# A graph, attention and MLP block: normed rows spread out, openings reordered, residual additions moved

**Trace summary.** The page is one execution under the profiler, slowest core; times in us unless marked ns, Lnnn a source line. Parts: engine busy times, 40 slices in busy tenths (PEclk is TensorE's granted clock), DMA queues, the critical chain, the costliest instruction groups (busy, mean ns, idle before and its releaser), DMA issues.

```text
span 1826.2 us, 32233 instructions
## 1 busy us (share of the span) xinstructions
PE 1648.5 (90%) x10735; PEld 1374.6 (75%) x10735; DVE 1110.7 (61%) x2291; ACT 711.2 (39%) x1346; POOL 849.3 (47%) x815
## 2 busy tenths in 40 slices
PE   1899988976899999999999999899999996899998
PEld 1788756755777888778878887788788774797896
DVE  7778768875556445654554566665456598683332
ACT  1223211115665445556555552465555552220010
POOL 3213001102487658584545456166566587283440
PEclk9899999988999999999999999899999997999999
DMA  3101000011031100030000000000000002121111
GB/s 116 35 7 47 13 1 29 18 43 56 12 125 39 38 19 6 1 131 13 13 12 13 7 1 29 18 13 11 9 7 12 2 18 69 40 75 35 47 35 56
DMA packets 24790, 58.08 MB, mean 32 GB/s; under 512 B 2537, under 2 KB 4805, under 8 KB 24013
## 3 DMA queue, kind: packets, MB, share of 16 engines
q1 hardware_dynamic: 24650, 56.18, 9.3%
HBM read 44.87 MB, written 11.30 MB: 31 GB/s over the span
## 4 chain that ended last, share of the span: by engine, by line
PE 71%; DVE 10%; issue 6%; POOL 4%; ACT 4%; DVEq 2%; DMA 2%; SPq 0%; POOLq 0%; ACTq 0%
PE ps L2292 13%; PE ps L2408 11%; PE ps L2477 8%; PE ps L2389 6%; PE ps L2076 5%; PE ps L2350 5%; PE ps L2393 5%; PE ps L2506 5%; PE ps L2213 2%; PE ps L2420 2%; PE ps L2089 2%; PE ps L2431 2%; ACT p_raw L1385 2%; DVE max_part L1815 1%; DMA tok_a<-in_x 1%
## 5 line engine op out<-in xcount | busy, mean ns | idle before, releaser
L1815 DVE TENSOR_REDUCE max_part<-ps 125x2 f32<-125x500 f32 x520 | 327.8, 674 | 203.8 <-PE ps L2350 179.4
L1385 ACT ACTIVATE p_raw<-ps 125x500 f32<-125x500 f32 x520 | 297.2, 586 | 276.9 <-PE ps L2393 266.3
L1093 POOL TENSOR_TENSOR p_sum<-p_sum,p_raw 125x500 f32<-125x500 f32 (+1 forms) x200 | 221.5, 1107 | 222.5 <-ACT p_raw L1385 216.0
L2408 PE MATMUL ps<-p_raw,v_rows 125*64 125x250 f32 x2080 | 247.3, 379 | 0.0
L1095 POOL TENSOR_TENSOR p_sum<-p_sum,p_raw 125x500 f32<-125x500 f32 (+1 forms) x200 | 217.2, 1086 | 15.7
L2408 PEld LDWEIGHTS ps<-p_raw,v_rows 125*64 125x64 f32 x2080 | 142.9, 137 | 72.9 <-issue 3.6
L1655 DVE TENSOR_SCALAR onehot<-iota_h,win_key,key_t 125x320 f16 x453 | 176.6, 390 | 0.5 <-issue 0.5
L2350 PE MATMUL ps<-k_both_a,q_both_a 128*125 128x250 f32 x520 | 143.9, 293 | 23.2 <-issue 9.1
L2389 PE MATMUL ps<-q_both_a,k_both_a 128*125 128x250 f32 x520 | 154.4, 317 | 9.6 <-issue 5.5
L2292 PE MATMUL ps<-xa_hi,w_hi 128*128 128x418 f32 (+1 forms) x448 | 149.8, 334 | 14.5 <-POOL w_lo L958 9.1
L1654 DVE TENSOR_SCALAR onehot<-iota_h,low_t 125x125 f16 x453 | 128.5, 284 | 47.4 <-issue 26.3
(11 more groups left out here) (398 smaller groups left out, 3776.0 us busy)
## 6 DMA issues: line engine op xcount, KB each, us to landing
w_raw<-in_w_mlp SPq DMA_DIRECT2D x32, 256.0 KB, 2.6
w_raw<-in_w_gps SPq DMA_DIRECT2D x16, 256.0 KB, 2.5
w_raw<-in_w_tp SPq DMA_DIRECT2D x16, 256.0 KB, 2.5
w_raw<-in_w_sp SPq DMA_DIRECT2D x12, 256.0 KB, 2.6
w_raw<-in_w_cr SPq DMA_DIRECT2D x12, 256.0 KB, 2.6
d_xt<-xb_hi SPq DMA_DIRECT2D x1, 2508.0 KB, 9.4
d_xt<-xb_lo SPq DMA_DIRECT2D x1, 2508.0 KB, 15.0
xa_hi<-d_xt SPq DMA_DIRECT2D x1, 2508.0 KB, 9.6
```

The costliest lines, as they stand in the source:

```text
L1093: pool.tensor_tensor(total, total, halves[0], ALU.add).then_inc(s_add, 1)
L1385: act.activation(p_raw[:, g % PR, :], ps[0:TOK, g % 2, 0:4 * TOK], ACT.Exp, scale=SCALE).then_inc(s_exp, 1)
L1815: dve.tensor_reduce(part[:, y, :, j], ps[0:TOK, bank, 0:4 * TOK].rearrange("p (h k) -> p h k", h=2), AX.X, ALU.max)\
L2408: ins = pe.matmul(ps[r, bank, 0:2 * TOK], v_rows[:, n % 2, kt, h, :], p_raw[:, (g - 1 + h) % PR, cols], start=(b == 0 and x == 0), stop=last)
```

**Old kernel.**

- median of 3 runs: 1829.27 us
- the profiled execution's own time: 1828.18 us
- its span: 1826.2 us
- PE busy: 1648.5 us (90%)
- DVE busy: 1110.7 us (61%)
- ACT busy: 711.2 us (39%)
- POOL busy: 849.3 us (47%)
- mean granted TensorE clock: 0.968
- chain that ended last, by engine: PE 71%, DVE 10%, issue 6%, POOL 4%, ACT 4%

**Reference program.**

```python
xn = layernorm(x)
x  = x + relu(xn @ W_self.T + mean_over_neighbours(xn) @ W_neigh.T + b) + linear_attention(xn)
x1 = x
x  = layernorm(x1)         # the normed rows: what the second layer gets
# second layer, 8 heads of 64, experts chosen by a router:
spatial  = attention(layernorm(x) * w_s + b_s)         # passes 0..3
temporal = xt + causal_attention(xt)                   # passes 4..7
fused    = cross_attention(spatial, temporal)          # passes 8..11
x  = x + fused
h2 = layernorm(x) * w_m + b_m
x  = x + gelu(h2 @ mlp_w1.T + mlp_b1) @ mlp_w2.T + mlp_b2
result = x1 + x
```

**Patch.** Three things are moved; no arithmetic is added or dropped. In the openings all ten maxima stand ahead of the second query block, and the turned values ahead of the rows of maxima and the first scores. The ten normed rows come one in each step from the fifth step of the last pass's fourth query block on, instead of two in each step from the sixth step of the fifth. The loads of x1, its additions on GpSimd and the additions of the bias on VectorE move from the first MLP layer's first two quarters to beside the second layer's first quarter.

```diff
--- before.py
+++ after.py
@@ -203,9 +203,8 @@
 
 
 OPENING = {n: [("K", n, 0), ("K", n, 1), ("K", n, 2), ("Q", n, 0), ("V", n, 0), ("V", n, 1)] + maxima(n, 0)[0:3] + [("V", n, 2)] + maxima(n, 0)[3:6]
-           + [("Q", n, 1)] + maxima(n, 0)[6:] + [("R", n, 0)] + value_turns(n)
+           + maxima(n, 0)[6:] + [("Q", n, 1)] + value_turns(n) + [("R", n, 0)]
            for n in (0, 8)}
-TURNS_BEHIND = 3
 OPEN_BANK = {("K", 0): 3, ("K", 1): 0, ("K", 2): 1, ("Q", 0): 2, ("V", 0): 3, ("V", 1): 0, ("V", 2): 1, ("Q", 1): 2}
 COST = {"K": 2.3, "V": 2.3, "Q": 1.4, "M": 0.24, "R": 0.2, "T": 0.7, "F": 3.0}
 LINEAR = "KVQF"
@@ -387,7 +386,7 @@
         if first:
             steps += [("J", 0), ("J", 1)]
         opened = OPENING[STEP[first][0]]
-        steps += opened[:-TURNS_BEHIND] + [("S", first + x) for x in range(LEAD)] + opened[-TURNS_BEHIND:]
+        steps += opened + [("S", first + x) for x in range(LEAD)]
         for g in range(first, end):
             if g + LEAD < end:
                 steps.append(("S", g + LEAD))
@@ -763,7 +762,7 @@
         TR_BANK = (6, 7, 4, 1)
         X_BANK = (6, 7, 0, 1)
         FIRST_ROWS = NT - 1
-        XN_AT = {FIRST[11, 4] + 5 + x: (2 * x, 2 * x + 1) for x in range(NT // 2)}
+        XN_AT = {FIRST[11, 3] + 4 + x: (x,) for x in range(NT)}
         XB_AT = {3 + 3 * x: x for x in range(2 * FB)}
 
         BIAS = [(sp_vecs, 0), (tp_vecs, 0), (vecs, V_CIN)]
@@ -907,16 +906,13 @@
             for x in range(2):
                 sp.dma_start(x1_back[:, 2 * x:2 * x + 2, :], d_x1[:, 2 * x:2 * x + 2, :]).then_inc(s_x1_back[x], 16)
             mlp_weights(3)
-            for n in range(3, 8):
-                if n < 7:
-                    mlp_weights(n + 1)
-                if n < 6:
-                    x = n - 1
-                    sp.wait_ge(s_base, 2 * (x - 1))
-                    sp.dma_start(x1_back[:, x % 2 * 2:x % 2 * 2 + 2, :], d_x1[:, 2 * x:2 * x + 2, :])\
-                        .then_inc(s_x1_back[x % 2], 16)
-            for n in range(8, len(MLP_BLOCKS)):
+            for n in range(4, len(MLP_BLOCKS)):
                 mlp_weights(n)
+                if n == block_no("down", 0, 3) + 1:
+                    for x in range(2, NT // 2):
+                        sp.wait_ge(s_base, 2 * (x - 1))
+                        sp.dma_start(x1_back[:, x % 2 * 2:x % 2 * 2 + 2, :], d_x1[:, 2 * x:2 * x + 2, :])\
+                            .then_inc(s_x1_back[x % 2], 16)
             out_dram = out.rearrange("(t p) d -> p t d", p=TOK)
             for t in range(0, NT, 2):
                 sp.wait_ge(s_acc, 3 * NT + t + 2)
@@ -1147,14 +1143,15 @@
                 span = slice(t0 * TOK, (t0 + nt) * TOK)
                 pool.wait_ge(s_bend, m + 1)
                 pool.tensor_copy(h2_hi[:, m % FB, span], bend[:, m % 4, 0:nt * TOK]).then_inc(s_h2_hi, 1)
-            for n in range(3, 8):
+            first_down = block_no("down", 0, 3) + 1
+            for n in range(3, first_down):
                 split_mlp(n)
-                for t in (2 * n - 6, 2 * n - 5):
-                    x = t // 2
-                    pool.wait_ge(s_x1_back[x % 2], 16 * (x // 2 + 1))
-                    pool.wait_ge(s_z, t + 1)
-                    pool.tensor_tensor(tok_x[:, t, :], tok_x[:, t, :], x1_back[:, t % 4, :], ALU.add).then_inc(s_base, 1)
-            for n in range(8, len(MLP_BLOCKS)):
+            for t in range(NT):
+                x = t // 2
+                pool.wait_ge(s_x1_back[x % 2], 16 * (x // 2 + 1))
+                pool.wait_ge(s_z, t + 1)
+                pool.tensor_tensor(tok_x[:, t, :], tok_x[:, t, :], x1_back[:, t % 4, :], ALU.add).then_inc(s_base, 1)
+            for n in range(first_down, len(MLP_BLOCKS)):
                 split_mlp(n)
 
 
@@ -1443,12 +1440,12 @@
                 value_feat(n, 1)
                 value_feat(n, 2)
                 query_hi(n, 1)
+                for b in range(3):
+                    value_hi(n, b)
                 row_in(n, 0)
                 query_copy(n, 1)
                 for x in range(LEAD):
                     exponent(first + x)
-                for b in range(3):
-                    value_hi(n, b)
                 for g in range(first, end):
                     if g + LEAD < end:
                         exponent(g + LEAD)
@@ -1902,11 +1899,9 @@
                 for p in range(3):
                     key_lo(n, p)
                 query_lo(n, 0)
-                for task in largest[:6]:
+                for task in largest:
                     maximum(*task[1:])
                 query_lo(n, 1)
-                for task in largest[6:]:
-                    maximum(*task[1:])
                 for g in range(first, end):
                     if STEP[g][0] in SHARED and STEP[g][3] == 1:
                         add_second_head(g)
@@ -2012,16 +2007,14 @@
                         dve.wait_ge(s_hid_hi, q + 1)
                         dve.tensor_tensor(hid_lo[i % 2][:, r, :], mlp_tmp[:, q % 2, :], f32(hid_hi[i % 2][:, r, :]),
                                           ALU.subtract).then_inc(s_hid, 1)
-                        for t in (2 * q - 4, 2 * q - 3):
-                            if 0 <= t < NT:
-                                dve.wait_ge(s_ld_down, 16)
-                                dve.wait_ge(s_base, t + 1)
-                                dve.tensor_tensor(tok_x[:, t, :], tok_x[:, t, :], bias_down[:, :], ALU.add).then_inc(s_based, 1)
                 else:
                     for t in range(NT):
+                        if i == 0:
+                            dve.wait_ge(s_ld_down, 16)
+                            dve.wait_ge(s_base, t + 1)
+                            dve.tensor_tensor(tok_x[:, t, :], tok_x[:, t, :], bias_down[:, :], ALU.add).then_inc(s_based, 1)
+                            dve.wait_ge(s_based, t + 1)
                         dve.wait_ge(s_down, NT * i + t + 1)
-                        if i == 0:
-                            dve.wait_ge(s_based, t + 1)
                         dve.tensor_tensor(tok_x[:, t, :], ps[0:TOK, 6 + t % 2, :], tok_x[:, t, :], ALU.add)\
                             .then_inc(s_acc, 1)
```

**Effect.** About level: a run takes 0.48% less time than it did.

| | before | after |
|---|---|---|
| median of 5 runs | 1829.27 us | 1819.33 us (1818.83 to 1821.52) |
| ratio to before | | 0.9952, 95% interval 0.9941 to 0.9964 |
| span of the profiled execution | 1826.2 us | 1817.3 us |
| PE busy | 1648.5 us | 1650.3 us |
| DVE busy | 1110.7 us | 1097.9 us |

What follows compares the result with a forecast made beforehand. In three places TensorE stands or is held back by another engine, so the savings lie largely on the path. Rows 7, second layer 6 and openings 3 give 16 us off 1829.3: 1813.5 us, range 1807 to 1821.

Steps and rivals of the forecast that it cites:

- the largest term: The normed rows at the end of the last attention pass, forecast to take 7 us off.
- Normed rows: End of the last attention pass: rows start eleven steps earlier; about 3.5 us absorbed by gaps, 3.5 us won unstretched: 7 us.
- the way to the other side: Last attention pass: a normed row waiting for its load stalls maxima, scores and products; about 1834 us, chance of slower 0.03.
- Additions beside the second layer: Second MLP layer's first quarter: x1 additions move behind GpSimd's weight split, so TensorE's hole and low clock mostly go: 6 us.
- Both terms: Second MLP layer's first quarter: the 3.4 us TensorE hole closes, and most of the low clock's 2.8 us goes.
- Openings: Both openings: turns and query block fill the time of the maxima; about 2 us each, less in the first: 3 us.

**Why the prediction was right in its direction and too large in its sum.**

The kernel got 9.9 us faster (1829.27 to 1819.33), inside the stated range of 1807 to 1821, but 15.8 us were forecast, and the shares of the three parts came out quite differently. That the sum landed in the range is partly luck: the largest term won nothing, and the openings won more than forecast. Measured alone the three parts took off 5.9, 1.6 and 5.1 us; their sum of 12.6 exceeds the whole's 9.9, and the intervals are too wide to read anything from that.

**The main cause of the gain** is two places where TensorE had stood still and had then run at a reduced clock. One is the opening of pass 8 (3.8 of the 8.9 us by which the profiled span shrank), the other the start of the second MLP layer (4.6 us). In the opening VectorE's last four maxima had waited for the second query block's copies, and at the second layer GpSimd had added x1 before it split the weights that TensorE needed. The third part, the spread-out rows, won nothing.

**Normed rows: 7 us forecast, 0.04 us in the trace. This is the step that failed.** The prediction said that the rows, started eleven steps earlier, would fall into gaps and run unstretched. They did run nearly unstretched, but VectorE first stood 8.04 us for the 2.5 MB that they need, which take 23.3 us from issue to landing; the prediction's sum put that wait at nothing. The kernel before issued that load at 1501.4 and touched it only at 1529.4, so no wait showed it. Yet the last of its packets ends at 1524.8 in the trace of that kernel, which fits 1501.4 + 23.3 = 1524.7, and the first row was to come at about 1517 (3.5 us behind the last column of maxima at 1513.67). The prediction named a row that waits for its load as the way to the other side, and gave slower a chance of 0.03. With the load of the changed kernel cut into two halves and nothing else, the wait fell to 1.94 us, the stretch shrank by 6.3 us in the trace, and the kernel took 1815.15 us (ratio 0.9932, against 0.9952 for the change; the intervals just touch). So the size forecast for the rows was about right, by the trace, for a kernel whose load is there in time. With the rows alone moved the kernel took 1826.40 us against 1828.01, with a wait of 7.59 us for the load.

**Additions beside the second layer: 6 us forecast, 4.6 us in the trace.** Both terms were right in kind: the 3.5 us hole, a wait for GpSimd's split weights, is gone, and the clock behind it stayed at 1.00 instead of 0.72. The prediction read GpSimd's 9.76 busy us before the quarter as partly x1 additions; in those 10 us it only split weights, and the additions (3.57 us from 1633.41 on) had pushed the splits back. That changes nothing in the sum. Left out was a new wait: the first sum of the quarter now needs a bias addition that stands behind the last hidden block on VectorE, and TensorE waits 1.6 us for that sum. Alone, this part took the kernel from 1827.58 to 1822.51 us, with the same 1.6 us wait.

**Openings: 3 us forecast; 3.8 us in the trace for the second one and 0.9 for all from the first to the second; 5.9 us measured with the openings alone (1822.09 against 1828.01, interval 4.4 to 10).** The size was too small and half of the reason wrong. The prediction credited the ten turned values (2.14 us) that leave the path behind the first scores. With the maxima moved ahead and the turned values left where they were, the opening of pass 8 took 32.46 us, less than with both (33.06; before 36.82), and the kernel 1823.60 us against 1827.58. All of the gain in that opening comes from the maxima: they no longer wait for the second query block's copies. The prediction also missed that the turns took 2.14 us only because TensorE ran at a granted clock of 0.50 to 0.56 there, behind 4 us in which it was busy for 0.27; at 1.00 they take 1.09. Putting them ahead costs 0.6 us in that opening: the chain then runs through ScalarE, which copies them out before the rows of maxima that the first score waits for. From the first opening to the second, though, only the kernels with both won 0.5 to 0.9 us (712.4 to 712.7 us, against 713.2 before and 713.3 with the maxima alone), and why was not tried. That the first opening would keep less was foreseen: about 2 us at its end, 0.9 at pass 8.

**Not foreseen: 1.4 us lost** between the projections and the up blocks, with no change of the work there. The same stretch took 46.5 us before and 47.9 after, and in the kernels with one part alone 46.5 to 47.6 us. Its length goes with the mean granted clock in it: 46.5 to 46.8 us in the three kernels with 0.92 (before is one), 47.0 to 47.3 in the three with 0.91, and 47.6 and 47.9 in the two with 0.87 (after is one). No run changed that clock by itself, so this is read from eight traces and not shown by an experiment.

**What to carry to other kernels.**

Before work is moved ahead, look up when its data lands: a load that is issued early enough shows no wait, and the slack between issue and first use is what an earlier start may spend. Splitting the load, with a semaphore for each half, costs one more DMA and here brought back 6.3 us in the trace. A short idle time of TensorE is worth more than its length where the granted clock falls behind it, so price the stretch behind a hole as well as the hole; and when two orders are changed at once, try the one that shortens the chain of waits by itself, as the other may cost in one place what it wins in another.

**What the runs showed of the hardware.**

The load of `tok_z`, 2500 KB into 125 partitions, took 23.3 us, where one of 2508 KB into 128 partitions of the same kernel took 9.7 us. The page of the changed kernel, in its DMA issues with their median time to landing, has the second; the first is the 23.33 us of the chain (`tok_z<-d_x`, issued at 1496.09):

```profile
xa_hi<-d_xt SPq DMA_DIRECT2D x1, 2508.0 KB, 9.7
```

While the load of 125 partitions runs, the mean busy share of the 16 DMA engines is three tenths (0.30 from 1498 to 1508), but for short times when other loads join it; the window 1496 to 1520, cut in 40 slices:

```profile
DMA  0591333133331333223349979982333233313133
```

The Trainium skill, on its page "DMA: Bandwidth & Descriptors", section "Why a DMA increments its semaphore by 16 and not by 1", says that a hardware-generated DMA is spread over the largest number of engines, at most 16, that divides the slowest dimension of both sides. For 125 partitions that is 5 engines of 16, 0.31; the share of three tenths agrees. So do the packets in the trace: the load's 125, of 20 KB each, ran 4.9 at a time on average, where the packets of the load into 128 partitions and of the one issued right behind it ran 14 at a time. A kernel with the rows in 128 partitions was not tried.

In the opening of pass 8, TensorE's granted clock fell from 1.00 (2.4 GHz) to 0.50 (1.2 GHz) within 4 us in which the engine was busy 0.27 us (mean 0.85 there, 0.50 in the next 3 us). In the changed kernel it was busy 1.82 of the same 4 us, and the clock stayed at 1.00. The three kernels with the old order all show that fall in this opening, and the five with the maxima ahead do not. The Trainium skill, page "TensorE: Matmul & The Clock Gate", section "HAM oscillation — how this bites in real kernels", says that waits between short bursts of matmuls throttle the array again, so that each burst starts at the lower rate. The rows of the opening agree.
